# Row distances from the product that turns the offsets, in the spread products' bank, with clamp and row tents on the Pool

## The diff under test

The product that turns the offsets takes, in place of a slice of the identity as moving data, the table `lift` of 126 columns for two images, so that it gives the six row distances of each tap at once, and the mask channels. It writes into `Db`, the bank of the spread products, instead of `Ob`. ScalarE takes the absolute value and the sigmoid from there. The clamp and the row tents move from VectorE to the Pool. The check of reach reduces `om` itself. The slots of many steps are set anew.

```diff
+    lift = np.zeros((2, 2, 32, 2 * 2 * LIFT + 1), np.float32)      # LIFT = TAPS * SPAN + TAPS
+    lift[:, :, 0:2 * TAPS, -1] = 1
+    for img in range(2):
+        for blk in range(2):
+            to = (2 * blk + img) * LIFT
+            lift[img, blk, ROW_ROW, to:to + TAPS * SPAN] = 1
+            for k in range(TAPS):
+                at = to + SPAN * k
+                lift[img, blk, TAPS + k, at:at + SPAN] = 1
+                lift[img, blk, ONE_ROW, at:at + SPAN] = 2 - np.arange(SPAN)
+                lift[img, blk, 2 * TAPS + k, to + TAPS * SPAN + k] = 1
...
-SPREAD_AT = {1: 0, 2: 1, 3: 2, 5: 3, 7: 4}
-DIST_AT = {1: 0, 2: 1, 3: 2, 5: 3, 7: 4}
-ROW_DIST_AT, ROW_TENT_AT, OFFSETS_AT, OFFSET_HIGH_AT, TURN_AT = 1, 1, 4, 7, 6
-Z_OUT_AT = (1, 3)
-RESIDUAL_AT = (0, 0, 0, 0, 0, 0, 0)
-NORM1_AT, A_HIGH_AT = 3, (3, 7)
-NORM2_AT, B_HIGH_AT = 0, (2, 5)
+SPREAD_AT = {1: 0, 2: 1, 3: 2, 4: 3, 6: 4}
+DIST_AT = {1: 0, 2: 1, 3: 2, 4: 3, 6: 4}
+ROW_DIST_AT, ROW_TENT_AT, OFFSETS_AT, OFFSET_HIGH_AT, TURN_AT = 7, 6, 4, 7, 7
+Z_OUT_AT = (2, 4)
+RESIDUAL_AT = (0, 0, 1, 0, 0, 0, 0)
+NORM1_AT, A_HIGH_AT = 3, (5, 6)
+NORM2_AT, B_HIGH_AT = 0, (3, 4)
 SIGMOID_AT = (3, 4)
-GATE_AT, SPLIT_AT = 1, 2
-SMALL_AT = (1, 4)
-KERNELS_AT = 3
+GATE_AT, SPLIT_AT = 0, 5
+SMALL_AT = (2, 3)
+KERNELS_AT = 2
-OFF_TAPS = ((), (0, 3, 1), (4, 6), (2, 5, 7, 8), (), (), (), ())
+OFF_TAPS = ((0,), (3,), (), (1, 4, 6, 2, 5), (7, 8), (), (), ())
-CONV_TAPS = ((), (), (), (), (), (0, 3), (1, 4), (6, 2, 5, 7, 8))
-Z_AT = (0, 2)
+CONV_TAPS = ((), (), (), (), (0, 3), (1, 4, 6), (), (2, 5, 7, 8))
+Z_AT = (1, 3)
...
 # TensorE
             def turn_offsets(g):
                 pe.wait_ge(s["om_v"], g + 1)
+                if g:
+                    pe.wait_ge(s["dist_a"], len(TAP_PAIRS) * (g - 1) + sum(h <= TURN_AT for h in SPREAD_AT))
                 for rp in range(RPS):
                     for blk in range(2):
-                        last = mm(Ob[64 * blk:64 * blk + 64, 64 * rp:64 * rp + 64].rearrange("p (i m) -> p i m", i=2)[:, :, 0:CH],
-                                  om[:, PXB * rp:PXB * rp + 64], offsets_of(blk), start=True, stop=True)
+                        last = mm(Db[64 * blk:64 * blk + 64, 2 * LIFT * rp:2 * LIFT * rp + 2 * LIFT],
+                                  om[:, PXB * rp:PXB * rp + 64], lift[:, 2 * LIFT * blk:2 * LIFT * blk + 2 * LIFT],
+                                  start=True, stop=True)
...
-            def spread(g, j):
+            def spread(g, j, turned_offsets):
                 if j == 0:
                     pe.wait_ge(s["oh_lo"], 2 * g + 2)
+                pe.wait_ge(s["abs_a"], turned_offsets)
...
 # the offset convolution of the next band
                     if g:
-                        pe.wait_ge(s["far_v"], g)
-                        pe.wait_ge(s["mask_a"], g)
+                        pe.wait_ge(s["om_v"], g)
...
 # ScalarE: masks and row_distance now both at ROW_DIST_AT, for band g2
             def row_distance(g):
-                act.wait_ge(s["rel_v"], g + 1)
-                f(flat(rel), flat(rel), ACT.Abs).then_inc(s["abs_a"], 1)
+                if g:
+                    act.wait_ge(s["tent_p"], g)
+                f(rel[:, :, :, :].rearrange("p a k r -> p a (k r)"), lifted()[:, :, 0:TAPS * SPAN], ACT.Abs)\
+                    .then_inc(s["abs_a"], 1)
...
 # VectorE
-                v.tensor_scalar(omx[:, :], om[:, 0:GPX], -W - 4.0, W + 4.0, ALU.max, ALU.min).then_inc(s["omx_v"], 1)
-            def row_offsets(g):
...
-                v.tensor_tensor(rel[:, :, :, :], dy.unsqueeze(3).broadcast_to([PXP, 2 * RPS, TAPS, SPAN]),
-                                rows[:, :].unsqueeze(1).unsqueeze(1).broadcast_to([PXP, 2 * RPS, TAPS, SPAN]), ALU.add)\
-                    .then_inc(s["rel_v"], 1)
-                v.tensor_reduce(far[:, g:g + 1], turned()[:, :, 0:2 * TAPS], AX.XY, ALU.max, apply_absolute_value=True)\
+            def reach(g):
+                v.tensor_reduce(far[:, g:g + 1], om[:, 0:GPX], AX.X, ALU.max, apply_absolute_value=True)\
                     .then_inc(s["far_v"], 1)
-            def row_tents(g):
-                v.tensor_scalar(wy[:, g % 2, :, :, :].rearrange("p a k r -> p (a k r)"), flat(rel), 1.0, -1.0,
-                                ALU.min, ALU.add).then_inc(s["tent_v"], 1)
...
 # Pool
+            def positions(g):
+                pool.wait_ge(s["om_v"], g + 1)
+                gp.tensor_scalar(omx[:, :], om[:, 0:GPX], -W - 4.0, W + 4.0, ALU.max, ALU.min).then_inc(s["omx_p"], 1)
+                pool.wait_ge(s["omx_p"], g + 1)
+
+            def row_weights(g):
+                pool.wait_ge(s["abs_a"], g + 1)
+                if g >= 2:
+                    pool.wait_ge(s["prod_v"], 2 * RPS * (g - 1))
+                gp.tensor_scalar(wy[:, g % 2, :, :, :].rearrange("p a k r -> p (a k r)"), flat(rel), 1.0, -1.0,
+                                 ALU.min, ALU.add).then_inc(s["tent_p"], 1)
+                pool.wait_ge(s["tent_p"], g + 1)
                 pool.wait_ge(s["mask_a"], g + 1)
                 w = wy[:, g % 2, :, :, :].rearrange("p a k r -> p (a k) r")
                 gp.tensor_tensor(w, w, mask[:, :].unsqueeze(2).broadcast_to([PXP, 2 * RPS * TAPS, SPAN]), ALU.mult)\
...
 # Pool, order within a band
             for q, b, g1, g2 in steps():
                 if g1 is not None:
-                    mask_rows(g1)
+                    row_weights(g1)
                 if b in NORM2 and is_pair(q + NORM2[b][0]):
-                    b_low(q + NORM2[b][0], NORM2[b][1])
+                    b_low(q + NORM2[b][0], NORM2[b][1], 0)
+                if g2 is not None:
+                    positions(g2)
+                if b in NORM2 and is_pair(q + NORM2[b][0]):
+                    b_low(q + NORM2[b][0], NORM2[b][1], 1)
```

More of the change, by code:

```diff
@@ L52 @@
 REACH = 2.0
-ONE_ROW, PX_ROW = CH, CH + 1
+ONE_ROW, PX_ROW, ROW_ROW = CH, CH + 1, CH + 2
+LIFT = TAPS * SPAN + TAPS
 TAP_PAIRS = ((0, 1), (2, 3), (4, 5), (6, 7), (8,))
@@ L68, in tables @@
         ramp[:, blk, PX_ROW] = BLK * blk + np.arange(BLK)
+        ramp[:, blk, ROW_ROW] = (np.arange(BAND) % 2).reshape(-1, 1)
         sel[:, blk, PX_ROW, :, blk] = 1
@@ L79, in tables @@
     pair_row = np.arange(PXP) % 64 // BLK % 2
-    rows = pair_row.reshape(-1, 1) + 2 - np.arange(SPAN).reshape(1, -1)
+    lift = np.zeros((2, 2, 32, 2 * 2 * LIFT + 1), np.float32)
[9 more added lines that the diff above has]
+                lift[img, blk, 2 * TAPS + k, to + TAPS * SPAN + k] = 1
     mix = np.kron(np.full((2 * YRP, 2 * YRP), 1.0 / (2 * YRP), np.float32), np.eye(OWN, dtype=np.float32))
@@ L87, in tables @@
                 sel=sel.reshape(128, -1), sel_all=sel_all.reshape(128, -1), ramp=ramp.reshape(128, -1),
-                rows=rows.astype(np.float32), mix=mix)
-SPREAD_AT = {1: 0, 2: 1, 3: 2, 5: 3, 7: 4}
-DIST_AT = {1: 0, 2: 1, 3: 2, 5: 3, 7: 4}
-ROW_DIST_AT, ROW_TENT_AT, OFFSETS_AT, OFFSET_HIGH_AT, TURN_AT = 1, 1, 4, 7, 6
-Z_OUT_AT = (1, 3)
-RESIDUAL_AT = (0, 0, 0, 0, 0, 0, 0)
-NORM1_AT, A_HIGH_AT = 3, (3, 7)
-NORM2_AT, B_HIGH_AT = 0, (2, 5)
+                lift=lift.reshape(128, -1), mix=mix)
+SPREAD_AT = {1: 0, 2: 1, 3: 2, 4: 3, 6: 4}
[5 more added lines that the diff above has]
+NORM2_AT, B_HIGH_AT = 0, (3, 4)
 SIGMOID_AT = (3, 4)
-GATE_AT, SPLIT_AT = 1, 2
-SMALL_AT = (1, 4)
-KERNELS_AT = 3
+GATE_AT, SPLIT_AT = 0, 5
+SMALL_AT = (2, 3)
+KERNELS_AT = 2
 SCALE_AT = 4
-OFF_TAPS = ((), (0, 3, 1), (4, 6), (2, 5, 7, 8), (), (), (), ())
+OFF_TAPS = ((0,), (3,), (), (1, 4, 6, 2, 5), (7, 8), (), (), ())
 EARLY_CONV_TAPS = ((0,), (3,), (1,), (4, 6), (2,), (5,), (7,), (8,))
-CONV_TAPS = ((), (), (), (), (), (0, 3), (1, 4), (6, 2, 5, 7, 8))
-Z_AT = (0, 2)
+CONV_TAPS = ((), (), (), (), (0, 3), (1, 4, 6), (), (2, 5, 7, 8))
+Z_AT = (1, 3)
 STATS1 = ((0, 5), (0, 6), (0, 7), (1, 1), (1, 3), (1, 5), (1, 6))
@@ L128, in build @@
 def build(nc, x, fc1t, fc2t, fc2b, cogt, w0t, wofft, boff, w1t, bias1, gamma, beta,
-          ident_d, grp_d, sel_d, sel_all_d, ramp_d, rows_d, mix_d, tap_rows_d, image_rows_d, out):
+          ident_d, grp_d, sel_d, sel_all_d, ramp_d, lift_d, mix_d, tap_rows_d, image_rows_d, out):
     with ExitStack() as ctx:
@@ L152, in build @@
         ramp = sb("ramp", [128, GPX])
-        rows = sb("rows", [PXP, SPAN])
+        lift = sb("lift", [128, 4 * LIFT + 1])
         tap_rows = sb("tap_rows", [PXP, 2 * RPS * TAPS])
@@ L203, in build @@
         wy = sb("wy", [PXP, 2, 2 * RPS, TAPS, SPAN])
-        far = sb("far", [PXP, PAIRS * BANDS])
-        farthest, too_far, ones, band_row = (sb(n, [PXP, 1]) for n in ("farthest", "too_far", "ones", "band_row"))
+        far = sb("far", [128, PAIRS * BANDS])
+        farthest, too_far = (sb(n, [128, 1]) for n in ("farthest", "too_far"))
+        band_row = sb("band_row", [PXP, 1])
         general = sb("general", [1, 1], I32)
@@ L223, in build @@
                  "cv_pe res_v st2_v gn2_v gn2_pe gn2_a nrm2 b_hi b_lo "
-                 "off_pe om_v omx_v oh_a oh_lo z_pe z_a pt_pe rel_v mask_a far_v abs_a tent_v wy_p "
```

(73 more changed lines are left out.)

## The program it belongs to

```python
x = x + _L0_conv_ref(_gn(x), ...)   # x: 32 x 64 x 56 x 56; dyn_w = sigmoid(cw) * weight, conv1 per image
x = x + _L1_conv_ref(_gn(x), ...)

# _L1_conv_ref
om = conv3x3(x, w_off) + b_off                       # 27 channels
dy, dx, m = (om[:, :9], om[:, 9:18], jax.nn.sigmoid(om[:, 18:]))
py = dy + row + ky
px = dx + column + kx
sampled = jax.vmap(_bilinear)(x, py, px)             # zero outside the image
sampled = sampled * m[:, None]
y = jnp.einsum('nckhw,ock->nohw', sampled, w.reshape(Cout, C, 9))
y = y + b[None, :, None, None]
# batch normalization over all images with gamma and beta, then relu
```

## Baseline

| | |
|---|---|
| median of 3 runs | 1808.25 us (1806.86 to 1814.4) |
| the profiled execution's own time, and its span | 1794.48 us, 1792.7 us |
| busy over the span | PE 88%, PEld 62%, DVE 85%, ACT 73%, POOL 39% |
| busy from 300 to 1600 us, of 1300 us | PE 1193.88, PEld 846.22, DVE 1160.29, ACT 1005.66, POOL 532.21 us |
| granted TensorE clock in that stretch | 0.98 |

### One profiled run, no edit

How to read it: one execution, slowest core, us unless ns; L and a number is a source line. 1 busy time by engine, 2 the same in 40 slices (tenths; PEclk the granted TensorE clock), 3 DMA queues, 4 the chain that set the end, 5 groups by cost and what they waited for, 6 DMA issues and landing times. The chain is left out here.

```text
span 1792.7 us, 111771 instructions; the slowest of 8 cores (1775.1 to 1792.7 us)
## 1 busy us (share of the span) xinstructions
PE 1570.9 (88%) x50342; PEld 1111.1 (62%) x50342; DVE 1521.0 (85%) x2743; ACT 1309.8 (73%) x2280; POOL 703.8 (39%) x601
## 2 busy tenths in 40 slices
PE   4878999899998989999898989989899898998873
PEld 2446666566666756666565666666666666666662
DVE  5558888899989898988988998898899889888875
ACT  3377678687878878777777877778687778777653
POOL 6263344334434443434433443344334344333310
PEclk9889999999999999999999999999899999999985
DMA  5133232322323232222322223232222322221133
GB/s 160 38 98 95 62 93 69 94 60 74 97 75 86 73 92 68 85 74 73 92 67 85 64 73 93 72 88 74 87 60 73 92 67 60 78 53 57 48 75 89
DMA packets 113401, 139.41 MB, mean 78 GB/s; under 512 B 27345, under 2 KB 101521, under 8 KB 110869
## 3 DMA queue, kind: packets, MB, share of 16 engines
q1 hardware_dynamic: 112917, 132.19, 26.0%
HBM read 30.27 MB, written 44.96 MB: 42 GB/s over the span
## 5 line engine op out<-in xcount | busy, mean ns | idle before, releaser
L586 PE MATMUL Vs<-z,xw 32*56 32x48 f32 x32256 | 644.4, 218 | 74.0 <-issue 48.0
L586 PEld LDWEIGHTS Vs<-z,xw 32*56 32x56 f32 x32256 | 525.6, 130 | 273.7 <-issue 186.5
L1044 DVE TENSOR_TENSOR prod<-Vs,wy 120x432 f32<-120x432 f32 x896 | 506.6, 598 | 166.0 <-PE Vs L586 164.2
L1053 DVE TENSOR_REDUCE yp<-prod 120x16 f32<-120x864 f32 x448 | 471.0, 1051 | 11.6
L794 ACT ACTIVATE dist<-Db 128x448 f32<-128x448 f32 (+1 forms) x560 | 280.9, 502 | 262.9 <-PE Db L563 258.7
L494 PE MATMUL Cv<-asp,dw 128*64 128x448 f16 x2520 | 365.5, 370 | 13.1 <-DVE xa L974 4.0
L1259 POOL TENSOR_TENSOR bsp<-xn,bsp 64x896 f16<-64x896 f32 x128 | 237.1, 1852 | 223.5 <-ACT bsp L740 221.4
L802 ACT ACTIVATE xw<-dist 128x448 f32<-128x448 f32 (+1 forms) x560 | 302.3, 540 | 17.8
L1248 POOL TENSOR_TENSOR asp<-xn,asp 64x784 f16<-64x784 f32 x128 | 207.6, 1622 | 166.2 <-ACT asp L734 160.7
L525 PE MATMUL Ob<-bsp,woff 128*32 128x224 f16 x5376 | 225.6, 267 | 43.8 <-issue 43.4
L1269 POOL TENSOR_TENSOR oh<-omx,oh 64x224 f16<-64x224 f32 x224 | 135.8, 606 | 301.6 <-ACT oh L763 289.7
(11 more groups left out here) (134 smaller groups left out, 1619.6 us busy)
## 6 DMA issues: line engine op xcount, KB each, us to landing
bwin<-bsp SPq DMA_DIRECT2D x448, 66.0 KB, 2.1
awin<-asp SPq DMA_DIRECT2D x448, 58.0 KB, 2.0
xa<-in_x SPq DMA_DIRECT2D x16, 1568.0 KB, 8.3
x<-xn SPq DMA_DIRECT2D x64, 392.0 KB, 3.2
offsets<-om SPq DMA_DIRECT2D x112, 112.0 KB, 1.7
x_own<-xa SPq DMA_DIRECT2D x128, 24.5 KB
xa<-x_own SPq DMA_DIRECT2D x4, 784.0 KB, 11.7
out<-last_mem SPq DMA_DIRECT2D x8, 392.0 KB, 4.2
```

Source lines behind the costliest of these rows:

```text
L586: last = mm(dst.rearrange("p (o k r) -> p o k r", o=OWN, k=TAPS)[:, :, k, :], xw[at:at + BC, g % 2, k, PXB * rp:PXB * rp + PXB], z[at:at + ...
L1044: v.tensor_tensor(prod[:, n % 2, i, :, :], Vs[u % 4][0:PXP, 0:m * OWN].rearrange("p (o m) -> p o m", o=OWN), wy[:, g % 2, 2 * rp + i, :, : ...
L1053: v.tensor_reduce(yp[:, q % 2, RPS * b + rp, :, :], prod[:, n % 2, :, :, :], AX.X, ALU.add)\
```

## Expected

TensorE was taken as the limit, slightly ahead of a nearly level VectorE. From 1808 us, 100 x 0.75 of waits came off, 45 for the wide product and 10 for a new wait went on: 1788 us, range 1755 to 1832.

## Timing with the edit

The edit saved 1.0% of the run time.

The changed kernel takes 1791.09 us (median of 4 runs, 1789.17 to 1842.87) against 1807.55 us of the kernel before in the same runs: a ratio of 0.9897, 95% interval 0.9865 to 0.993, so it is 1.0% faster.

The account below looks back on a forecast made before the run.

Parts of the forecast that it names:

- TensorE wins back 75 us of waits for VectorE: TensorE's waits, mainly for VectorE to free sample-product banks: estimated 100 us over the run, counted at 0.75.
- 159 us: VectorE's work per run: four operations of 201.7 us go, a wider reach check of 43 us comes, about 159 us less.
- The wide product costs 45 us: Turning product on TensorE, 126 moving columns for 54: 67 us more if scaled by columns, about 45 if part is overhead.
- 10 us for the new wait of the spreads on ScalarE: First spread of a band, sharing its bank, needs ScalarE's sigmoid and absolute value: 10 us charged for bands where ScalarE is delayed.

## Afterwards

### Why the prediction was right, and where its terms were not

The forecast was 1788 us (1755 to 1832) and faster; the kernel took 1791.09 us, a ratio of 0.9897 (0.9865 to 0.993). The time and the direction were right, but that the sum came out is luck: two of its terms, 75 us won by TensorE and 45 us paid for the wide product, were far too large and happened to cancel, and one was missing. In what follows, idle is what TensorE is not busy of the 1300 us from 300 to 1600, as a mean of the eight cores.

**The main cause.** The kernel is faster because the clamp and the row tents left VectorE for the Pool. With these two moved alone, in the old kernel with its old slots, product and bank, the time was 1790.99 us (ratio 0.9888, 0.9848 to 0.9928), the whole gain. The Pool's order of work was changed with them and not tested apart. VectorE's own waits that went with the two are too short to be the cause: 3.9 us ahead of the clamp and 2.2 us ahead of the tents in the whole run. The rest of the change, the wide turning product with its distances, the other bank and the new slots, adds up to nothing that these intervals show. It is not nothing part by part: with nearly all slots put back the changed kernel took 1874.28 us (ratio 1.0343), so the rest loses about 80 us in that arrangement and the new slots win about as much. The new slots without the rest of the change were not run.

**"TensorE wins back 75 us of waits for VectorE."** This step failed in its size and in its reason: the relief of VectorE was worth 18 us. It took 44.2 us of waiting for the banks of the sample products as TensorE time lost to VectorE's load, and added the 13.8 us of the products themselves. The 44.2 us are those of the weight loads, which overlap the matmuls. On core 7 of the kernel before, TensorE's own waits in the same stretch are

```profile
PE Ob L525 <- issue: 37.3, 47, 1.3
...
PE Vs L586 <- DVE prod L1044: 13.8, 22, 1.3
...
PE Cv L503 <- DVE mv L983: 10.0, 13, 0.8
```

Nor was the 44.2 us wait due to the load. It fell to 6.2 us in the changed kernel, and it stayed at 7.5 us when 1.25 us of VectorE work a band was put back; but it was 48.5 us when VectorE was relieved in the old slots, and 35.5 us in the changed kernel with nearly all old slots. The slots make it go, not the relief.

What the relief is worth was measured twice: 18 us by moving the two operations alone, and 9 (by the ratios) to 12.6 us (by the medians), in the other direction, by putting VectorE's load back into the changed kernel (1803.65 us, ratio 0.9949, 0.9916 to 0.9981). VectorE's busy time itself fell by 133.5 us (1521.0 to 1387.5, slowest cores), where 159 us had been added up from the rows: the records of neighbouring operations overlap by up to 0.1 us, as the VectorE rows below show. With the two operations moved alone, TensorE's waits ahead of the offset taps fell from 37.4 to 11.0 us in 1300 and those for the statistics from 10.1 to 6.2 us, while those ahead of the sample products rose from 38.7 to 51.4 us; idle fell from 101.8 to 89.8 us. The waits that fell stand at the start of a band, where TensorE reaches its first offset tap and, once in seven bands, a statistics product before VectorE has delivered. The kernel before shows it on core 7, in the timelines of TensorE and VectorE (start, length in us):

```profile
1073.98 0.28 PE L525 MATMUL Ob<-bsp,woff 128*32 128x224 f16 x4 [1.31 <-issue]
...
1075.51 0.38 PE L503 MATMUL Cv<-mv,grp 128*128 128x1 f32 x2 [0.84 <-DVE mv L983]
```

```profile
1073.07 0.60 DVE L1020 TENSOR_TENSOR rel<-Ob,rows 120x432 f32<-120x432 f32 x1
1073.58 0.30 DVE L1023 TENSOR_REDUCE far<-Ob 120x1 f32<-120x144 f32 x1
```

The profile calls the first wait "issue", but the tap needs the reach check, which ends at 1073.88, and starts 0.1 us later. Moving the first taps one half step later took this wait away (36.4 to 8.5 us in 1300, means of cores 4 to 7) and won nothing (ratio 1.0023, 0.9991 to 1.0056): the statistics' product then waited 28.5 us for VectorE instead of 10.1, and the projection 15.6 us for ScalarE instead of under 1.5. That the load is the cause is shown by the two runs that changed it; that each single wait is only the place where it shows is read from this one, and not separated there from ScalarE's part.

**"The wide product costs 45 us."** The duration was sized about right: 0.95 us a band against 0.45, which is 56 us from start to start or 41 us of busy time (76.0 to 116.9). What failed is that TensorE's time is paid one to one. Narrowed to the old width in the changed kernel, the product was 45 us shorter (116.9 to 71.6 us busy) and the time stayed (1790.32 us). Doubled in the old kernel, it cost 11 us for 33 us more of busy time. Two things absorbed it. First, waits: idle rose from 64.8 to 83.2 us with the narrow product, in part right behind it, ahead of the spreads (17.7 to 24.8 us), and it fell from 101.8 to 91.9 us with the doubled one. Second, with the narrow product, the speed of the other matmuls: they took 19.9 us longer, at a granted clock of 0.953 against 0.969 with the wide product. In the old kernel the doubled product raised the mean clock from 0.949 to 0.955, but not between the two profiled executions (0.954 in both). More idle time went with a lower clock in these pairs, though not in all: with nearly all slots put back idle was 97.9 us and the clock 0.945, against 101.8 us and 0.949 before. That the clock causes its part of the time was not tested by itself.

The clock is shown by core 7 of the kernel before, in windows of its span (busy us of PE, PEld, DVE, ACT, POOL with instruction counts, then granted clock, DMA share and GB/s):

```profile
1077.00:1083.80 6.80, 4.73 (x167) 3.28 (x160) 6.13 (x12) 6.45 (x11) 0.95 (x1) 1.00 0.76 273
1083.80:1087.20 3.40, 2.58 (x51) 1.95 (x50) 0.63 (x1) 0.14 (x1) 1.21 (x2) 0.58 0.20 52
1087.20:1090.60 3.40, 3.40 (x90) 2.21 (x91) 2.00 (x4) 2.58 (x4) 0.64 (x1) 0.92 0.00 0
```

```profile
1084.62 1.00 PE L586 MATMUL Vs<-z,xw 32*56 32x48 f32 x33 [2.89 <-issue]
1085.55 0.59 PE L494 MATMUL Cv<-asp,dw 128*64 128x448 f16 x2
...
1086.68 1.05 PE L551 MATMUL Ob<-ident,om 128*64 128x54 f32 x16
```

TensorE stood still for 2.89 us, for a cause that the profile does not name, and came back at a mean clock of 0.58, mostly the 1.2 GHz level: the turning product took 1.05 us there, against 0.62 us at 1009.62, where the granted clock was 1.00, the 2.4 GHz level. The Trainium skill says, in "TensorE: Matmul & The Clock Gate", Part 1, that "the default state is throttled, and activity releases the throttle". This trace agrees: the mean clock was 1.00 in the window in which the pause began, 0.58 in the one in which it ended and 0.92 in the next, in which TensorE was busy throughout.

**"10 us for the new wait of the spreads on ScalarE."** This wait was not measured by itself. With the turned offsets put back into their old bank the time was 1793.09 us (ratio 0.9896), but that trades one wait for another: ahead of the spreads TensorE waits 17.7 us in 1300 with the new bank, none of it named as a wait for the absolute values, and under 1 us with the old one, while ahead of the offset taps it waits 10.4 and 37.7 us. So the choice of the bank is worth nothing that can be measured, and the price of the wait stays open.

**The slots.** The forecast gave them no term, and they were the largest of all: some 80 us. Those of the projection alone are 13 to 15 us (1806.16 us with them put back). With nearly all slots put back, TensorE waited 2.1 us once in seven bands for ScalarE's copies of a finished result, which had come to stand behind the later turn, and 1.0 us with only those of the projection put back. Which of the other settings hold the remaining 65 us or so stays open.

### What to carry to other kernels

When two engines run nearly level, first move alone what is cheapest to move, here two operations of VectorE to a Pool that was 39% busy, and time it: that was the whole gain, and the rest of a large change added nothing to it. A wait of a weight load is no idle time of TensorE; take what can be won from the waits of the matmuls. A wait in a profile tells where an engine is late, not what makes it late: before a gain is read from it, ask whether the same load would only appear at the next semaphore, and whether a slot would remove it as well. TensorE time that is taken away or added beside a wait is not paid one to one; look at the wait behind it and at the granted clock before summing it.

### What had not been expected

- Cutting 45 us of TensorE's busy time left the kernel's time unchanged, with the clock down from 0.969 to 0.953; adding 33 us of it to the kernel before cost 11 us, with the clock up from 0.949 to 0.955.
- The same tents of 120x432 elements took 375 ns on VectorE and 1662 ns on the Pool, 4.4 times as long; the clamp of 128x224 took 537 and 967 ns. The Trainium skill, in "GPSIMD Engine Reference", section 4.1, calls the Pool about twice as slow for two inputs and roughly at line rate for one. Both operations have one input, so these rows differ from it, and the measurement decides. It did no harm here, as the Pool was busy for 56% of the span after the change.
